# A graph layer on one core: node rows three chunks ahead, stage ends without GpSimd's drain, another order in the first messages chunk, and sum rows that start at 2e-9 and 1

## The chip, the core and the metric

The program runs on one core of a Trainium2 chip. A core has five engines: TensorE (PE), VectorE (DVE), ScalarE (ACT), GpSimd (POOL) and SyncE (SP, which here only issues DMAs and waits). They share an on-chip memory of 128 partitions and meet only through semaphores. The time is that of the device for one execution, in microseconds (us); less is better.

## What is computed

50,000 nodes with rows of 128 numbers and 50,000 edges, sorted by their end node `dst`. Two residual blocks follow each other, each with a layer norm and a ReLU ahead of it:

```
h = relu(layernorm(x));  x = x + attention(h)      # first block
h = relu(layernorm(x));  x = x + messages(h)       # second block

attention: xt = h @ W.T + bias (4 heads of 32)
           alpha = softmax over the edges of one dst of leaky_relu(a_src[src] + a_dst[dst])
           out[dst] = sum of alpha * xt[src]

messages:  z = relu(h[src] @ W1a + h[dst] @ W1b + b1)
           mask = sigmoid(z @ W2 + b2)
           seg[src] = sum of mask;  w = mask / (seg[src] + 1e-9)
           agg[src] = sum of w * h[dst];  deg[src] = number of edges
           emb = 0.5 * h + 0.5 * agg where deg > 0, else h
           out = relu(emb @ Wl + bl)
```

## The kernel before

The program has six blocks. A block is a piece of code for every engine; at its end each engine runs a drain instruction of its own and all engines meet in a barrier. In order: opening (L382), edges_sorted (L482, nothing is done when the edges come sorted, as here), nodes_in (L665), attention (L1097), messages (L1499) and nodes_out (L1753).

**nodes_in.** The nodes are cut into 39 chunks of 1280 rows (10 columns of 128) and a tail chunk of 80 rows, the edges, as 392 columns of 128, into 40 chunks of 10 columns. GpSimd gathers the dst node's x row of each edge (L703, 392 gathers of 128 rows) into one of five buffers. It waits before each chunk for `indexed` and for `e_stored`, the semaphore of SyncE's store of the chunk five before (L683, into the table by_dst). Node and edge chunks go through the engines in slots: slot n takes node chunk n and edge chunk n - LAG, with LAG = 2. For a slot, VectorE takes the statistics (L802 for edges, L814 and on for both), ScalarE normalizes, PE transposes and multiplies, and two slots later VectorE keeps the results (`keep`, L845 to L851, and `keep_scores`, L860 and L864). SyncE stores a node chunk's rows into two tables, by_src (132 wide) and node_pairs (260 wide), and both stores count up the one semaphore `stored`. During the body of slot 39's statistics VectorE also makes the marks of the edges, a run of small operations over 392 columns. Behind its last gather GpSimd waits for all of `stored` and then issues attention's first 14 picks (`first.pick`, L282, gathers from by_src); all this is still in the block of nodes_in. The semaphores of the two blocks ahead are cleared by SyncE at the start of this block.

**attention.** 28 chunks of 14 edge columns. GpSimd picks source rows (L282) three chunks ahead and puts finished rows into node_pairs (L1112). ScalarE zeroes a tile at the start (L1349), and SyncE writes it over the table `sums`, one row of 130 numbers per node: 128 for the sums, column D (128) for the sum of the masks, column D + 1 for the number of edges.

**messages.** 28 chunks of 14 edge columns. GpSimd gathers (`pick`, L1503) two chunks ahead and adds results to `sums` in memory (`add_two`, L1510), two adds and two picks in turn, and waits before each two adds until the adds before have landed (`added`). Before the adds of a chunk it waits for all five groups of ScalarE's copies out of PSUM (`v_kept`, L1679) and for the row numbers (`to_done`). VectorE scans the rows (L1611), matches the keys of the next chunk (`match`, L1575 and L1580, on rows that PE makes with `rows_of_keys`, L1692), forms the logits (L1633 to L1640), copies the indices of the chunk after the next (L1564, L1565) and forms the messages (L1645, L1646). The first two chunks and the last two are written out, the 24 between run in a loop.

**nodes_out.** 40 chunks again, ten buffers. SyncE loads sums and node rows up to eight chunks ahead and stores the result. VectorE's `scales` turns columns D and D + 1 of the sums and the norm's scale and bias into factors for a chunk four ahead, in three parts with a wait on the counter `step` between them; `mix` (L1779), `finish` (L1788) and `settle` (L1796) are VectorE's main work. GpSimd does nothing there.

`wait_apart` (L73 and L81 in the trace) is a wait that, in a loop, is followed by an increment of a counter of its engine's own.

## Time and profile before

| | us |
|---|---|
| median of 3 runs | 3139.48 |
| lowest and highest of them | 3133.77 and 3148.25 |
| the profiled execution | 3132.05 |
| its span in the trace | 3130.2 |
| GpSimd busy | 2165.4 (69%) |
| VectorE busy | 1948.1 (62%) |
| PE busy | 1294.9 (41%) |
| ScalarE busy | 1194.3 (38%) |

The mean granted clock of TensorE was 0.675 of full speed. The profile is of one execution, somewhat faster than the median. In its rows the engine's name is followed by the line of the code, the operation and the tiles that it writes and reads; `POOLq` or `SPq` is that engine's sequencer. The part in brackets is how long the engine was idle just before, and what ended the wait; `issue` means that the profile shows nothing that it waited for. A share of busy time is an average over blocks with different limits, so each block has to be read by itself.

### The profile page before, as it was taken

To read this page: it belongs to the slowest core of one execution; us is meant where nothing else is said; L and a number is where in the kernel's file an instruction comes from. 1 tells how busy PE (TensorE), PEld (TensorE's weight loads), DVE (VectorE), ACT (ScalarE), POOL (GpSimd) and SP (SyncE) were. 2 spreads that over 40 slices of the span, in tenths; PEclk is the share of its full clock that TensorE was granted. 3 is DMA by queue.
4 is the path that set the end of the run, shared out by engine and by line. 5 is a ranking of instruction groups with operands and counts; after the bars stand their busy time and mean duration, and the time that the engine had idled before them with its cause. 6 is when DMAs were issued, how large, how long until landed. Compare 5 with 4: busy or idle time off the path is not lost. (4 is left out here: it accounts for less than half of the span.)

```text
span 3130.2 us, 35666 instructions
## 1 busy us (share of the span) xinstructions
PE 1294.9 (41%) x8254; PEld 1179.0 (38%) x8254; DVE 1948.1 (62%) x5893; ACT 1194.3 (38%) x2705; POOL 2165.4 (69%) x1973
## 2 busy tenths in 40 slices
PE   5888886212311221112244344334323433331676
PEld 5778886111211221111244333233323332320555
DVE  6777766687687666767565445435444544431999
ACT  5777775333333333334222121122112121202887
POOL 6777775677777777777668888888888888863000
PEclk8888887555565556555566666566656665665999
DMA  6999996444444444444233333333434444433996
GB/s 210 313 317 322 318 314 241 140 136 132 157 142 132 141 144 143 131 131 132 96 79 62 62 62 61 62 63 61 62 61 75 78 82 81 75 34 92 307 326 200
DMA packets 332480, 451.82 MB, mean 144 GB/s; under 512 B 43206, under 2 KB 272128, under 8 KB 327390
## 3 DMA queue, kind: packets, MB, share of 16 engines
q1 hardware_dynamic: 216542, 312.63, 29.3%
q0 software_dynamic: 113088, 137.57, 23.0%
q10 hardware_dynamic: 2752, 0.60, 0.1%
q14 instruction: 71, 0.58, 0.1%
q8 instruction: 27, 0.44, 0.1%
HBM read 209.19 MB, written 261.01 MB: 150 GB/s over the span
## 5 line engine op out<-in xcount | busy, mean ns | idle before, releaser
L1510 POOL DMA_INDIRECT sums<-me_out,me_to x392 | 634.3, 1618 | 154.6 <-issue 114.8
L1503 POOL DMA_INDIRECT me_prod<-node_pairs,me_at x392 | 388.7, 992 | 136.1 <-issue 118.8
L282 POOL DMA_INDIRECT at_src<-by_src,src_at x392 | 374.8, 956 | 151.5 <-issue 117.9
L1112 POOL DMA_INDIRECT node_pairs<-at_out,put_at x392 | 387.9, 990 | 119.4 <-issue 119.4
L703 POOL DMA_INDIRECT dst_rows<-in_x_dram,in_dst_at x392 | 373.7, 953 | 132.7 <-issue 115.7
L1393 PE MATMUL at_ps_t<-ident,at_h 128*128 128x128 f32 x392 | 102.0, 404 | 776.4 <-ACT at_h L1366 684.0
L1393 PEld LDWEIGHTS at_ps_t<-ident,at_h 128*128 128x128 f32 x392 | 71.8, 211 | 792.8 <-ACT at_h L1366 792.3
L1714 PE MATMUL me_ps_q<-w_dst,me_turned 128*128 128x128 f32 x784 | 142.1, 345 | 378.4 <-DVE me_prod L1633 378.4
L1575 DVE SCALAR_TENSOR_TENSOR me_same<-me_ps_r,me_keys,upto 128x128 f32<-128x128 f32 x392 | 115.2, 347 | 273.2 <-PE me_ps_r L1692 273.1
L1714 PEld LDWEIGHTS me_ps_q<-w_dst,me_turned 128*128 128x128 f32 x784 | 130.6, 255 | 388.6 <-issue 383.5
L1725 PE MATMUL me_ps_v<-me_msg,me_same 128*128 128x130 f32 x784 | 173.3, 353 | 201.4 <-DVE me_msg L1646 201.4
L1725 PEld LDWEIGHTS me_ps_v<-me_msg,me_same 128*128 128x128 f32 x784 | 150.2, 263 | 209.5 <-issue 180.0
L1627 DVE TENSOR_TENSOR me_to<-me_to_f,me_spill 128x14 int32<-128x14 f32 x28 | 4.9, 173 | 344.3 <-DMA sums<-me_out,me_to 344.3
L1846 ACT ACTIVATE no_mixed<-no_x,no_small 128x128 f32<-128x128 f32 x391 | 165.7, 485 | 71.5 <-DVE no_small L1814 71.5
L983 PE MATMUL ps_a<-proj,turned 128*128 128x132 f32 (+1 forms) x782 | 175.3, 310 | 12.1 <-DVE pair_rows L851 9.9
L1667 ACT ACTIVATE me_turned<-me_ps_t 128x512 f32<-128x512 f32 x112 | 61.0, 544 | 312.1 <-PE me_ps_t L1703 311.5
L1673 ACT ACTIVATE me_held<-me_logit,b 128x14 f32<-128x14 f32 x28 | 7.7, 276 | 437.9 <-DVE me_logit L1640 437.9
L1277 DVE TENSOR_TENSOR at_out<-at_ps_p,b 128x512 f32<-128x512 f32 x112 | 67.4, 622 | 164.4 <-PE at_ps_p L1403 163.5
L984 PE MATMUL ps_b<-w_src,turned 128*128 128x128 f32 (+1 forms) x782 | 169.5, 303 | 0.0
L920 ACT ACTIVATE src_rows<-pair_rows,small 128x128 f32<-128x128 f32 x391 | 166.4, 488 | 0.5 <-DVE small L838 0.5
L1366 ACT ACTIVATE at_h<-at_out,at_small 128x128 f32<-128x128 f32 x392 | 153.8, 480 | 26.8 <-DVE at_small L1255 26.8
L1692 PE MATMUL me_ps_r<-ident,me_keys 128*128 128x128 f32 x392 | 88.4, 357 | 172.0 <-DVE me_cross L1580 156.5
(259 smaller groups left out, 4536.3 us busy)
## 6 DMA issues: line engine op xcount, KB each, us to landing
node_pairs<-pair_rows SPq DMA_DIRECT2D x39, 1300.0 KB
at_dst<-by_dst SPq DMA_DIRECT2D x28, 924.0 KB, 8.4
by_src<-src_rows SPq DMA_DIRECT2D x39, 660.0 KB
by_dst<-dst_rows SPq DMA_DIRECT2D x39, 660.0 KB
sums<-zeros SPq DMA_DIRECT2D x28, 910.0 KB
no_total<-sums SPq DMA_DIRECT2D x39, 650.0 KB, 7.2
h_rev<-at_h SPq DMA_DIRECT2D x28, 896.0 KB, 3.7
me_h<-h_rev SPq DMA_DIRECT2D x196, 128.0 KB, 2.1
```

Of the source, the lines that this page charges most:

```text
L282: pool.indirect_dma_start(self.rows[b][:, j, :], None, by_src[:, :], bass.IndirectOffsetOnAxis(self.at[b][:, j:j + 1], 0)).then_inc(self.p ...
L703: pool.indirect_dma_start(dst_rows[coming.buf][:, j, 0:D], None, x[:, :], bass.IndirectOffsetOnAxis(dst_at[coming.buf][:, j:j + 1], 0)).th ...
L920: ins = act.activation(src_rows[node.buf][0:p, j, 0:D], pair_rows[node.buf][0:p, j, 0:D], ACT.Relu, bias=s[0:p, 7, j:j + 1], scale=s[0:p, ...
L983: pe.matmul(ps_a[b][0:p, i * XT:(i + 1) * XT], turned[b][:, i, 0:p], k.proj[:, 0:XT], start=True, stop=True)
L984: ins = pe.matmul(ps_b[b][0:p, i * D:(i + 1) * D], turned[b][:, i, 0:p], k.w1_src[:, :], start=True, stop=True)
L1112: pool.indirect_dma_start(pairs[:, :], bass.IndirectOffsetOnAxis(put_at[b][:, j:j + 1], 0), out_rows[b][:, j, :], None, bounds_check=N - 1 ...
L1393: ins = pe.transpose(ps_t[:, i * P:(i + 1) * P], h_rows[b][:, EC - 1 - (j + i), :], k.ident[:, :])
L1503: pool.indirect_dma_start(prod[b][:, j, :], None, halves[:, :], bass.IndirectOffsetOnAxis(at_in[b][:, j:j + 1], 0)).then_inc(picked[b], 16)
L1510: pool.indirect_dma_start(sums[:, :], bass.IndirectOffsetOnAxis(at_out[b][:, i:i + 1], 0), out[b][:, i, :], None, compute_op=ALU.add).then ...
L1714: ins = pe.matmul(ps_q[g % 2][:, i * D:(i + 1) * D], turned[g % 2][:, i, :], k.w1_dst[:, :], start=True, stop=True)
L1725: ins = pe.matmul(into, same[b][:, j + i, :], msg[:, j + i, :], start=True, stop=not two)
L1846: ins = act.activation(mixed[ch.buf][0:p, j, :], x1[ch.buf][0:p, j, 0:D], ACT.Relu, bias=s[0:p, 5, j:j + 1], scale=s[0:p, 4, j:j + 1])
```

## The change

It has seven parts.

1. LAG is 3. Slot n takes node chunk n and edge chunk n - 3; there are 43 slots in place of 42.
2. The stores of by_src and of node_pairs have semaphores of their own, and GpSimd waits for those of by_src alone before it picks.
3. All six blocks are made with `no_gpsimd_drain=True`: GpSimd's drain is left out of the built program at each end; the other engines' drains and the barrier stay.
4. Semaphores are held to the end of the program, except those of nodes_in, which SyncE clears near the end of attention. The clears at the start of nodes_in stay.
5. The tile written over `sums` holds 2e-9 in column D and 1 in column D + 1 (three activations in place of one). Messages add twice the mask in column D and -0.5 in column D + 1.
6. In chunk 0 of messages, `match(1)` and `rows_of_keys(1)` come after the messages and their products, and GpSimd waits for a group of `v_kept` before each two adds and no longer for all five before the first. The clearing of xn[1] covers its last slot alone.
7. `scales` of nodes_out is two operations in its first part: the larger of column D + 1 and 0.5, times scale and bias, and the reciprocal of column D.

```diff
-LAG = 2
+LAG = 3
...
-    with nc.Block() as block:
+    with nc.Block(no_gpsimd_drain=True) as block:
...
-                    wait_apart(sp, k.sp_past, stored[ch.buf], 32 * ch.turn)
+                    wait_apart(sp, k.sp_past, src_stored[ch.buf], 16 * ch.turn)
+                    wait_apart(sp, k.sp_past, stored[ch.buf], 16 * ch.turn)
...
-                    for table, rows, width in ((by_src, src_rows, XT), (pairs, pair_rows, PAIR)):
-                        sp.dma_start(ch.rows(table, slice(0, width)), rows[ch.buf][part]).then_inc(stored[ch.buf], 16)
+                    sp.dma_start(ch.rows(by_src, slice(0, XT)), src_rows[ch.buf][part]).then_inc(src_stored[ch.buf], 16)
+                    sp.dma_start(ch.rows(pairs, slice(0, PAIR)), pair_rows[ch.buf][part]).then_inc(stored[ch.buf], 16)
...
             for h in range(NB):
-                wait_apart(pool, k.pool_past, stored[h], 32 * uses(h, NB))
+                wait_apart(pool, k.pool_past, src_stored[h], 16 * uses(h, NB))
             first.pick(pool, k, by_src, 0, 0)
...
             store_h(ECHUNKS - 1, 1)
-            sp.dma_start(sums[P * T:P * T + P, :], zeros[:, 0:AGG]).then_inc(zeroed, 16)
+            for sem in spent:
+                sp.sem_clear(sem)
+            sp.dma_start(sums[P * T:P * T + P, :], blank[:, 0, :]).then_inc(zeroed, 16)
...
-            act.activation(zeros[:, :], k.ones[:, 0:1].to_broadcast([P, EC * AGG]), ACT.Copy, scale=0.0).then_inc(cleared, 1)
+            one = k.ones[:, 0:1].to_broadcast([P, EC])
+            act.activation(blank[:, :, 0:D], one.unsqueeze(2).to_broadcast([P, EC, D]), ACT.Copy, scale=0.0)
+            act.activation(blank[:, :, D], one, ACT.Copy, scale=2e-9)
+            act.activation(blank[:, :, D + 1], one, ACT.Copy).then_inc(cleared, 1)
...
             def add_two(c, b, j):
 
+                wait_apart(pool, k.pool_past, v_kept, NV * c + (j + 1) // VG + 1)
                 wait_apart(pool, k.pool_past, added, 16 * (EC * c + j))
...
-                wait_apart(pool, k.pool_past, v_kept, NV * c + NV)
                 wait_apart(pool, k.pool_past, to_done, c + 1)
...
-            v.memset(xn[1][:, :, :], 0.0)
+            v.memset(xn[1][:, :, EC:SLOTS], 0.0)
...
-            v.memset(msg[:, :, D + 1:AGG], 1.0).then_inc(set_up, 1)
+            v.memset(msg[:, :, D + 1:AGG], -0.5).then_inc(set_up, 1)
...
-                v.tensor_copy(msg[:, :, D:D + 1], mask.unsqueeze(2))
+                v.tensor_scalar(msg[:, :, D], mask, 2.0, None, op0=ALU.mult)
...
                 if part == 0:
                     v.wait_ge(sum_in[ch.buf], 16 * (ch.turn + 1))
-                    v.tensor_scalar(s[0:p, 0, 0:n], a[0:p, 0:n, D], 1e-9, 2.0, op0=ALU.add, op1=ALU.mult)
-                    v.tensor_scalar(s[0:p, 1, 0:n], a[0:p, 0:n, D + 1], 1.0, -0.5, op0=ALU.min, op1=ALU.mult).then_inc(step, 1)
-                elif part == 1:
-                    v.wait_ge(step, STEPS * ch.c + 1)
-                    v.reciprocal(s[0:p, 3, 0:n], s[0:p, 0, 0:n])
-                    v.tensor_scalar(s[0:p, 2, 0:n], s[0:p, 1, 0:n], 1.0, None, op0=ALU.add).then_inc(step, 1)
-                elif part == 2:
-                    v.wait_ge(step, STEPS * ch.c + 2)
                     v.wait_ge(x_in[ch.buf], 16 * (ch.turn + Ahead.PIECES))
                     wait_past(v, norm_done, ch.c - (NB_OUT - 1))
-                    v.tensor_tensor(s[0:p, 4:6, 0:n], x[0:p, 0:n, D:HW].rearrange("p j two -> p two j"),
-                                    s[0:p, 2, 0:n].unsqueeze(1).to_broadcast([p, 2, n]), op=ALU.mult).then_inc(biased, 1)
+                    v.scalar_tensor_tensor(out=s[0:p, 4:6, 0:n], in0=a[0:p, 0:n, D + 1].unsqueeze(1).to_broadcast([p, 2, n]),
+                                           scalar=0.5, in1=x[0:p, 0:n, D:HW].rearrange("p j two -> p two j"),
+                                           op0=ALU.max, op1=ALU.mult).then_inc(biased, 1)
+                    v.reciprocal(s[0:p, 3, 0:n], a[0:p, 0:n, D]).then_inc(step, 1)
```

Parts 6 and 7 move instructions, which the rows of the built programs show. First VectorE in chunk 0 of messages; me_same and me_cross are what `match` writes, me_to the row numbers of chunk 0. Before:

```order
L1621 TENSOR_TENSOR me_to_f<-me_once,me_less 128x14
L1575 SCALAR_TENSOR_TENSOR me_same,me_cnt<-me_ps_r,me_keys,upto 128x128 x4
L1580 SCALAR_TENSOR_TENSOR me_cross,me_cross_cnt<-me_ps_r,me_keys,ones 128x128 x2
...
L1627 TENSOR_TENSOR me_to<-me_to_f,me_spill 128x14
L1633 TENSOR_TENSOR me_prod<-me_prod,me_ps_q 128x4x128
L1636 SCALAR_TENSOR_TENSOR me_prod<-me_prod,w 128x4x128
```

After the change:

```order
L1628 TENSOR_TENSOR me_to_f<-me_once,me_less 128x14
L1635 TENSOR_TENSOR me_to<-me_to_f,me_spill 128x14
L1641 TENSOR_TENSOR me_prod<-me_prod,me_ps_q 128x4x128
L1644 SCALAR_TENSOR_TENSOR me_prod<-me_prod,w 128x4x128
...
L1648 TENSOR_REDUCE me_logit<-me_prod 128x14
L1571 COPY me_keys<-e_key_rev 128x14
L1572 COPY me_at<-e_pick_rev 128x14
L1653 TENSOR_SCALAR me_msg<-me_held 128x14
L1654 TENSOR_TENSOR me_msg<-me_xn,me_held 128x14x128
L1582 SCALAR_TENSOR_TENSOR me_same,me_cnt<-me_ps_r,me_keys,upto 128x128 x4
L1587 SCALAR_TENSOR_TENSOR me_cross,me_cross_cnt<-me_ps_r,me_keys,ones 128x128 x2
```

Chunk 1's match, eight such rows, has moved from before chunk 0's products to behind its messages.

Then GpSimd in the loop of messages, at the second two adds of a chunk. An ISA or REGISTER_ALU row at L73 is a step of `wait_apart`. Before:

```order
L1503 DMA me_prod<-node_pairs,me_at 128x130 x2
L73 ISA
L1510 DMA sums<-me_out,me_to 50304x130 [waits me_added]
L1510 DMA sums<-me_out,me_to 50304x130
L1503 DMA me_prod<-node_pairs,me_at 128x130 x2
```

After the change:

```order
L1510 DMA me_prod<-node_pairs,me_at 128x130 x2
L73 REGISTER_ALU
L73 ISA [waits me_v_kept]
L1518 DMA sums<-me_out,me_to 50304x130 [waits me_added]
L1518 DMA sums<-me_out,me_to 50304x130
L1510 DMA me_prod<-node_pairs,me_at 128x130 x2
```

One wait, on `v_kept`, has come to stand ahead of the wait on `added`, with the same work before and behind it.

Last VectorE in a chunk of nodes_out, from `scales` on. Before:

```order
L1804 TENSOR_SCALAR no_small<-no_total 128x10
L1805 TENSOR_SCALAR no_small<-no_total 128x10
L1788 TENSOR_TENSOR no_total<-no_ps_y,bl 128x3x128
L1779 SCALAR_TENSOR_TENSOR no_mixed<-no_total,no_small,no_mixed 128x128 x3
L1808 RECIPROCAL no_small<-no_small 128x10
L1809 TENSOR_SCALAR no_small<-no_small 128x10
L1788 TENSOR_TENSOR no_total<-no_ps_y,bl 128x3x128
L1779 SCALAR_TENSOR_TENSOR no_mixed<-no_total,no_small,no_mixed 128x128 x3
L1814 TENSOR_TENSOR no_small<-no_x,no_small 128x20
```

After the change:

```order
L1818 SCALAR_TENSOR_TENSOR no_small<-no_total,no_x 128x20
L1821 RECIPROCAL no_small<-no_total 128x10
L1800 TENSOR_TENSOR no_total<-no_ps_y,bl 128x3x128
L1791 SCALAR_TENSOR_TENSOR no_mixed<-no_total,no_small,no_mixed 128x128 x3
L1800 TENSOR_TENSOR no_total<-no_ps_y,bl 128x3x128
```

Two small operations stand together where five stood in three places; the large ones keep their order.

## Rows read from the trace of the kernel before

**Rows 1.** The page, first part: busy us (share of the span) xinstructions.

```profile
PE 1294.9 (41%) x8254; PEld 1179.0 (38%) x8254; DVE 1948.1 (62%) x5893; ACT 1194.3 (38%) x2705; POOL 2165.4 (69%) x1973
```

**Rows 2.** Timeline of GpSimd: start us, us, engine, line, operation [idle before <-releaser].

```profile
328.82 0.95 POOL L703 DMA_INDIRECT dst_rows<-in_x_dram,in_dst_at  x1 [0.30 <-issue]
...
1840.01 2.07 POOL L1510 DMA_INDIRECT sums<-me_out,me_to  x1 [0.30 <-issue]
...
1846.88 1.63 POOL L1510 DMA_INDIRECT sums<-me_out,me_to  x1 [0.31 <-issue]
```

**Rows 3.** Timeline of GpSimd between nodes_in and attention.

```profile
534.21 0.95 POOL L282 DMA_INDIRECT at_src<-by_src,src_at  x1 [24.69 <-DMA node_pairs<-pair_rows]
...
550.54 0.95 POOL L282 DMA_INDIRECT at_src<-by_src,src_at  x1 [0.30 <-issue]
559.51 0.95 POOL L282 DMA_INDIRECT at_src<-by_src,src_at  x1 [8.01 <-POOLq L665]
```

**Rows 4.** Timeline of GpSimd in messages' chunks 0 and 1.

```profile
1603.40 0.95 POOL L1503 DMA_INDIRECT me_prod<-node_pairs,me_at  x1 [6.35 <-DVE me_at L1565]
...
1614.08 1.63 POOL L1510 DMA_INDIRECT sums<-me_out,me_to  x1 [8.47 <-ACT me_out L1679]
...
1659.34 1.63 POOL L1510 DMA_INDIRECT sums<-me_out,me_to  x1 [0.30 <-issue]
```

**Rows 5.** A stretch of nodes_out: busy us of engines, clock, DMA share, GB/s.

```profile
3000.00:3040.00 40.00, 28.17 (x194) 22.24 (x194) 39.79 (x133) 33.63 (x92) 0.00 (x0) 1.00 1.08 327
```

**Rows 6.** The blocks' own lines: ns min/median/max, first and last start us.

```profile
L482 POOLq DRAIN  x1: 34/34/34, 10.1 to 10.1; - x1
...
L665 POOLq DRAIN  x1: 18398/18398/18398, 540.2 to 540.2; - x1
L665 DVEq DRAIN  x1: 17/17/17, 540.3 to 540.3; - x1
...
L1097 POOLq DRAIN  x1: 8476/8476/8476, 1552.7 to 1552.7; - x1
...
L1499 POOLq DRAIN  x1: 5930/5930/5930, 2867.0 to 2867.0; - x1
```

**Rows 7.** Timeline of VectorE in nodes_in.

```profile
484.08 2.03 DVE L802 BATCH_NORM_STATS2 stats<-dst_rows 128x6 f32<-128x128 f32 x10 [1.61 <-DMA dst_rows<-in_x_dram,in_dst_at]
...
496.14 2.01 DVE L802 BATCH_NORM_STATS2 stats<-dst_rows 128x6 f32<-128x128 f32 x10
...
525.73 0.28 DVE L851 TENSOR_TENSOR pair_rows<-ps_b,b 80x128 f32<-80x128 f32 x1
```

**Rows 8.** Timeline of SyncE's queue at the end of nodes_in.

```profile
526.04 0.89 SPq L679 DMA_DIRECT2D by_src<-src_rows  x1
```

**Rows 9.** Waits in nodes_in: us in total, times, longest us.

```profile
POOL dst_rows L703 <- DMA by_dst<-dst_rows: 7.5, 12, 1.4
...
DVE stats L802 <- DMA dst_rows<-in_x_dram,in_dst_at: 37.8, 16, 5.8
```

**Rows 10.** Timeline of VectorE in messages' chunk 0.

```profile
1586.89 0.35 DVE L1575 SCALAR_TENSOR_TENSOR me_same<-me_ps_r,me_keys,upto 128x128 f32<-128x128 f32 x1 [7.47 <-PE me_ps_r L1692]
```

**Rows 11.** Timeline of ScalarE in messages' chunks 0 and 1.

```profile
1595.20 0.39 ACT L1667 ACTIVATE me_turned<-me_ps_t 128x256 f32<-128x256 f32 x1 [10.15 <-PE me_ps_t L1703]
...
1609.07 0.50 ACT L1679 ACTIVATE me_out<-me_ps_v 128x390 f32<-128x390 f32 x1 [5.91 <-PE me_ps_v L1727]
...
1640.31 0.50 ACT L1679 ACTIVATE me_out<-me_ps_v 128x390 f32<-128x390 f32 x1 [5.91 <-PE me_ps_v L1727]
```

**Rows 12.** Timeline of VectorE in nodes_out.

```profile
3007.37 0.21 DVE L1808 RECIPROCAL no_small<-no_small 128x10 f32<-128x10 f32 x1
...
3007.52 0.55 DVE L1788 TENSOR_TENSOR no_total<-no_ps_y,bl 128x384 f32<-128x384 f32 x1
...
3008.77 0.19 DVE L1814 TENSOR_TENSOR no_small<-no_x,no_small 128x20 f32<-128x20 f32 x1
3008.87 0.55 DVE L1788 TENSOR_TENSOR no_total<-no_ps_y,bl 128x384 f32<-128x384 f32 x1
```

More of the change, by code:

```diff
@@ L480, in edges_sorted @@
     passes = [(0, P, by_low), (1, T, by_dst)]
-    with nc.Block() as block:
+    with nc.Block(no_gpsimd_drain=True) as block:
         @block.gpsimd
@@ L663, in sections @@
         return parts + ([(P, slice(NC, NC + columns(edge)))] if edge else [])
-    with nc.Block() as block:
+    with nc.Block(no_gpsimd_drain=True) as block:
         @block.sync
@@ L1014, in _, with attention @@
             ins.then_inc(key_turned, 1)
-def attention(nc, m, k, e, first, x, by_src, by_dst, pairs, h_rev, sums, joint):
+def attention(nc, m, k, e, first, spent, x, by_src, by_dst, pairs, h_rev, sums, joint):
     TG = 4
@@ L1051, in attention @@
     turned = [m.sb(f"at_turned{i}", [P, TG, P]) for i in range(2)]
-    zeros = m.sb("zeros", [P, EC * AGG])
+    blank = m.sb("blank", [P, EC, AGG])
     ps_t = m.ps("at_ps_t")
@@ L1095, in attention @@
         m.sem("j_tails_out"), m.sem("j_summed"), m.sem("j_normed"), m.sem("j_h_kept"), m.sem("j_ready"))
-    with nc.Block() as block:
+    with nc.Block(no_gpsimd_drain=True) as block:
         @block.gpsimd
@@ L1497, in chunks_but_last @@
         body(ECHUNKS - 1, 1, ECHUNKS // 2 - 1, after=False)
-    with nc.Block() as block:
+    with nc.Block(no_gpsimd_drain=True) as block:
         @block.gpsimd
@@ L1621, in chunk @@
                 v.tensor_tensor(to_f[:, :], once[:, :], less[:, :], op=ALU.mult).then_inc(step, 1)
-                if after:
+                opening = isinstance(c, int) and c == 0
+                if after and not opening:
                     match(c + 1, 1 - b)
@@ L1698, in chunk @@
             def chunk(c, b, turn, after=True):
+                opening = isinstance(c, int) and c == 0
                 def turn_over(g):
@@ L1715, in chunk @@
                     ins.then_inc(q_done, 1)
-                    if g == 1 and after:
+                    if g == 1 and after and not opening:
                         rows_of_keys(c + 1, 1 - b)
@@ L1728, in chunk @@
                     ins.then_inc(v_done, 1)
+                if opening:
+                    rows_of_keys(c + 1, 1 - b)
             chunks_but_last(pe, chunk)
@@ L1750, in nodes_out @@
         m.sem("no_mul_done"), m.sem("no_y_done"), m.sem("no_res_done"))
-    STEPS = 2
-    with nc.Block() as block:
+    with nc.Block(no_gpsimd_drain=True) as block:
         @block.sync
@@ L1822, in body @@
                     v.wait_ge(norm_done, next_.c + 1)
+                    v.wait_ge(step, next_.c + 1)
                 for g in range(NGROUPS):
@@ L1924, in run @@
                 part(nc, m, k, *args)
-                if sem_ctx:
-                    spent.extend(m.taken)
-                else:
-                    early.close()
-        run(opening, e, src, dst, flag, coeffs, lin_weight, lin_bias, att_src, att_dst, w1, b1, w2, b2, wl, bl, sem_ctx=early)
-        run(edges_sorted, e, flag, by_low, by_key, sem_ctx=early)
-        with ExitStack() as middle:
-            first = First(Mem(nc, middle))
-            run(nodes_in, e, first, joint, x, by_src, by_dst, pairs, spent)
-            run(attention, e, first, x, by_src, by_dst, pairs, h_rev, sums, joint)
+                return m.taken
+        spent = run(opening, e, src, dst, flag, coeffs, lin_weight, lin_bias, att_src, att_dst, w1, b1, w2, b2, wl, bl, sem_ctx=early)
+        spent += run(edges_sorted, e, flag, by_low, by_key, sem_ctx=early)
+        with ExitStack() as middle:
+            first = First(Mem(nc, middle, outer))
+            spent = run(nodes_in, e, first, joint, x, by_src, by_dst, pairs, spent, sem_ctx=middle_sems)
+            early.close()
+            run(attention, e, first, spent, x, by_src, by_dst, pairs, h_rev, sums, joint)
+        middle_sems.close()
         with ExitStack() as late:
```

12 lines of the change are left out of this document (7 added, 5 removed).

## The prediction

> **What bounds the kernel now.** I read the busy shares first: GpSimd is the busiest engine with 69% [rows 1], and between its indirect DMAs stand issue gaps of 0.30 us that nothing outside it makes [rows 2]. So from the first gather to the last add the time is GpSimd's chain of indirect DMAs, and only two things shorten it: real gaps in that chain (anything over 0.6 us in its timeline), and what lies before and after it. I then went through the gaps. The large ones stand at the borders of stages. Between the last gather of nodes_in and attention's first pick GpSimd waits 24.69 us, and 14 picks later another 8.01 us for its own sequencer [rows 3]. In messages it waits 6.35 us for the indices of chunk 2 and 8.47 us for ScalarE's copy of chunk 0's sums [rows 4]. After GpSimd's last add the chain goes through the drain of the messages stage to nodes_out, where VectorE is busy 39.79 of 40 us [rows 5] and sets the pace alone. The sum below is made against the profiled execution (3132.05 us, span 3130.2 us), which lies 7.4 us under the median of 3139.48.
>
> **The drains.** The rows of the blocks' ends show what GpSimd's drain takes: 18.40 us at nodes_in (begun at 540.2 while its own picks still ran to 551.5, so 7.1 us behind them), 8.48 us at attention, 5.93 us at messages [rows 6]. Every other engine is through with its own by then, VectorE at 540.3 [rows 6]. The drain at edges_sorted, where GpSimd has issued nothing, takes 0.03 us [rows 6], and at it and at opening's nothing is to be had. Attention's drain is followed by the barrier and the messages stage, whose first pick comes after it by the same steps in either kernel: **8.5 us**. I take all of it, since the kernel waits for the landing of all its puts by semaphores before the drain; the low end is 6. At messages the drain stands between the landed adds and SyncE's first load for nodes_out: **5.9 us**. Here nothing of GpSimd follows, so nothing can take its place.
>
> **The end of nodes_in.** With node rows three chunks ahead, the slot that holds the last node chunk takes the sums of an edge chunk whose gather ended one chunk earlier. In the trace VectorE's statistics of two neighbouring edge chunks start at 484.08 and 496.14, and the first of the two waits for its gather [rows 7]; so the tail chunk's rows, kept from 525.73 on [rows 7], are kept 12.06 us earlier. GpSimd no longer waits for the pair rows. They are issued right behind the by_src rows and are twice their width, and theirs is the landing that ended the 24.69 us; between 1 and 4 of the 8.2 us from SyncE's issue of by_src at 526.04 [rows 8] to the pick at 534.21 [rows 3] are theirs by their share of the bytes, I take 3. Against that stands the start: the rows of an edge chunk are stored one slot later, and GpSimd's gather into the same buffer waits for that. Such waits cost 7.5 us in 12 places before, 1.4 us the longest [rows 9]. Later on the distance is the same as before, since the slots themselves run one gather earlier; but at the first chunks VectorE has not yet won the 12 us. Of its 37.8 us of waits for gathers [rows 9] it can give up some, the rest GpSimd pays. I take 2 us, from 0 to 6. The first pick thus comes at 534.21 - 12.06 - 3 + 2 = 521.2. The burst of 14 takes 16.33 us from first to last start, and 1.26 more to the next [rows 3]: 538.7. Without the drain the barrier goes by VectorE, which was done at 540.3 and has a slot more but starts them earlier; if it is not one bit sooner, the pick after the barrier starts at 541.2. I take 540.0 in place of 559.51 [rows 3]: **19.5 us**, of it 7.1 to 8 for the drain. The low end is 12 (waits at the start of 6, and VectorE's end later than now), the high end 22.
> In attention the picks lead the puts by three chunks in both kernels, and the stage then runs at GpSimd's pace; the fill of the blank rows in three ScalarE activations in place of one stands before ScalarE's first work there, which waits for VectorE, so I cost it at nothing (0.5 us if that cover is gone). SyncE's clears of the old semaphores go past its last store of attention, where it waits anyway: nothing.
>
> **The first chunk of messages.** In the trace PE makes the key rows of chunk 1 in the middle of chunk 0's products, and VectorE matches them before it may touch chunk 0's products: 7.47 us of wait, then the match from 1586.89 to 1595.6, 8.7 us [rows 10]. ScalarE's last turn of chunk 0 waits 10.15 us for PE, to 1595.20 [rows 11]. Without that it comes at some 1586.3, by the pitch of the turns ahead of it: 8.9 us earlier, and with it logits, masks and sums. The first copy of sums ends at 1609.57 [rows 11], so at 1600.7 after the change, and its group is now enough for the first pair of adds. GpSimd itself is free for it at 1614.08 - 8.47 - 6.35 = 1599.3 [rows 4], its wait for chunk 2's indices being gone by the same shift, 8.9 us against 6.35. The adds start at 1600.7 in place of 1614.08: 13.4 us. Groups follow each other by some 1.1 us and a pair with its picks takes 4.5, so the later groups are in time. The price: chunk 1's match now follows chunk 0's messages, and chunk 1's adds are due 13.4 us before their 1659.34 [rows 4], at 1645.9. Chunk 1's first copy of sums begins at 1640.31 [rows 11], 5.6 us ahead of that; if the whole match (8.7 us) came on top, GpSimd would wait 3.1 us. I take 1, since VectorE waits for PE ahead of its next match. **12.4 us**, from 8 (the shift being 6 and not 8.9) to 14.
>
> **The finer waits.** GpSimd gets one more wait, counter step and register step for each of six pairs a chunk in 24 looped chunks, 144 in all; queued behind each are the adds and picks of the chain that bounds the stage. What a wait costs there is not plain. The first gather of a chunk in nodes_in has two waits and takes 0.95 us like its neighbours; the first add of a looped chunk has three and takes 2.07 where the next first-of-pair has one and takes 1.63 [rows 2]. A pair now has two, as the gather has: I take 0, and keep (2.07 - 1.63) / 2 = 0.22 us each, 32 us in all, as a rival.
>
> **nodes_out.** Of VectorE's five small operations a chunk, the time to count is from start to start, since the next begins before the one before it has ended: the pair at 3007.37 holds up its successor by 0.15 and the one at 3008.77 by 0.10 [rows 12]; with the pair at L1804 and L1805 taken like the first, together 0.40 us. After the change one product on 20 columns (0.10) and a reciprocal (0.13) stand in their place, 0.23. By 40 chunks: **7.0 us**, nearly all on the path, since VectorE has no idle time there. The DMA share of 1.08 [rows 5] speaks for a lower end: if the transfers bound the middle of the stage, only half is left (3.5); they run chunks ahead, so I don't take it. The high end is 9, with the start of the stage. The Trainium skill's VectorE: DVE Perf Modes, "The DRAIN you can't avoid", says that the next operation doesn't start until the pipe is empty, so that each operation costs its whole duration. By that rule the five would cost about twice what the starts show, the edit 14 to 18 us, and the kernel would end some 7 to 11 us under my forecast. The trace here disagrees: the operation after the one at 3008.77 starts 0.10 us later although that one lasts 0.19 [rows 12], so the rule gets no chance of its own.
>
> **Sum.** 19.5 + 8.5 + 12.4 + 5.9 + 7.0 = 53.3 us. 3132.05 - 53.3 = 3078.8 for a run like the profiled one, and 7.4 more for the median: **3086**. The low ends give 12 + 6 + 8 + 5.9 + 3.5 = 35.4 (3104), the high ends 22 + 8.5 + 14 + 5.9 + 9 = 59.4 (3080). The three runs of before span 14.5 us, so a median wanders by some more: my own range is 3072 to 3107.
>
> **Rivals.**
> *The drain's work only moves.* Descriptors may still be on their way when GpSimd's last instruction is recorded as ended; then the first GpSimd instruction of the next stage waits as long as the drain did. For it: 7.1, 8.5 and 5.9 us can't be a fixed cost, as the 0.03 us at edges_sorted show [rows 6]. Against it: before attention's drain all its puts had landed, and picks ran back to back in the same queue without such a stop. It would cost 8.0 + 8.5 again (nodes_out has no GpSimd work): 3103. (The Trainium skill's Perfetto Trace Analysis, "DMA Instruction — SWDGE (GPSIMD)", says that the recorded end is when the last descriptor is written, not when data has moved; no row here shows what the drain waits for.)
> *The finer waits cost.* 32 us as above: 3118, still faster, with adds of 1.8 us where 1.63 stood.
> *The lead gives nothing.* GpSimd's waits for by_dst stores at the first chunks eat the slot that was won, 12 us: 3098.
> *Slower: stores one slot later stall every gather.* If VectorE doesn't win its slot at all, because its pace of 12.06 us is PE's and not the gathers', then each of the 35 gather chunks that reuse a buffer waits for its store. It decides the sign at 53.3 / 35 = 1.5 us a chunk, and gives a slower kernel by over 0.5% from (53.3 + 15.7) / 35 = 2.0 us: over 3155. Against it: 1.4 us was the longest such wait [rows 9], and VectorE's waits for gathers show that it is the one that waits.
> *The reorder does nothing,* since chunk 1 pays it all back and the drains weren't on the path: within 0.5%.
>
> **Chances.** My forecast 0.71; drains moved 0.09; lead gives nothing 0.08; finer waits cost 0.07; little or nothing 0.03; stalls at every gather 0.02. The range holds the first three: 3072 to 3107. A change under 0.5% (15.7 us) can't be told from none here. Faster by more has all but the last two and some of the waits' case: 0.93; same 0.05; slower 0.02.
>
> **What would show it.** In the changed kernel's profile: no idle time of 8 us between GpSimd's 14 picks and the next ones, and these at about 540 (right), or one long first pick (drain moved). A first pick at about 521. Waits for by_dst stores of under 10 us in all; 20 would mean the lead is paid back. Messages' first adds with no 6 and 8 us of wait ahead of them, and under 2.5 us of wait before chunk 1's adds. First-of-pair adds of 1.63 us in the loop; 1.8 would mean that waits cost. nodes_out at 5.96 us a chunk in place of 6.13. Wrong in the whole: any new wait of GpSimd that comes once a chunk.

## The result

The changed kernel takes 3118.78 us (median of 8 runs, 3114.75 to 3128.92) against 3139.64 (8 runs of before in the same comparison, 3131.59 to 3148.25). The ratio is 0.9946, with a 95% interval of 0.9932 to 0.9960: 21 us are gained, 0.5%, where 53 were forecast. The profiled execution of the changed kernel took 3122.65 us, 3.9 more than its median, and that of before took 7.6 less than its own.

The first rows of its page (busy time, share of the span, instructions):

```profile
span 3120.9 us, 35990 instructions
...
PE 1297.3 (42%) x8254; PEld 1190.2 (38%) x8254; DVE 1942.1 (62%) x5782; ACT 1195.2 (38%) x2708; POOL 2166.0 (69%) x1973
```

GpSimd's work is the same to a microsecond. What differs is where it stands idle. I cut both spans at the same seven events, all starts of instructions:

| from one event to the next | before | changed |
|---|---|---|
| start to attention's second 14 picks | 559.5 | 580.7 |
| to messages' first pick | 1002.6 | 995.1 |
| to messages' first add | 52.0 | 37.9 |
| to chunk 26's first add | 1175.5 | 1175.2 |
| to the last add | 73.8 | 78.9 |
| to SyncE's first load of nodes_out | 9.8 | 3.7 |
| to the end | 257.1 | 249.5 |
| span | 3130.2 | 3120.9 |

Five stretches went as forecast. The first one became 21 us longer and not 19.5 shorter, and the stretch of the last adds grew by 5 us. These are two single executions. Executions of one kernel differ mainly in this first stretch, and by the estimate given with the experiment on the lead some 11 of the 21 us are such scatter. In that first stretch, the rows of GpSimd that answer to [rows 3]:

```profile
546.48 0.95 POOL L705 DMA_INDIRECT dst_rows<-in_x_dram,in_dst_at  x1 [0.30 <-issue]
563.13 0.95 POOL L282 DMA_INDIRECT at_src<-by_src,src_at  x1 [15.70 <-DMA by_src<-src_rows]
...
579.46 0.95 POOL L282 DMA_INDIRECT at_src<-by_src,src_at  x1 [0.30 <-issue]
580.72 0.95 POOL L282 DMA_INDIRECT at_src<-by_src,src_at  x1 [0.30 <-issue]
```

The 8.01 us for its own sequencer are gone, and the picks run back to back over the end of the block. But the last gather of nodes_in starts at 546.48, where the one of before started at 508.5. The waits of GpSimd (us in total, times, longest) answer to [rows 9]:

```profile
POOL dst_rows L705 <- DMA by_dst<-dst_rows: 47.9, 17, 7.7
POOL sums L1518 <- DMA sums<-me_out,me_to: 29.9, 12, 2.6
POOL at_src L282 <- DMA by_src<-src_rows: 15.7, 1, 15.7
...
POOL sums L1518 <- ACT me_out L1689: 7.6, 18, 2.4
```

By_dst stores now hold it up for 47.9 us, up to 7.7 at a time, in place of 7.5. In messages the two long waits of [rows 4] are gone; in its timeline GpSimd goes from its picks straight to the first add, 37.9 us behind the first pick:

```profile
1575.80 1.00 POOL L1510 DMA_INDIRECT me_prod<-node_pairs,me_at  x1 [2.45 <-DVE me_at L1572]
...
1612.47 0.95 POOL L1510 DMA_INDIRECT me_prod<-node_pairs,me_at  x1 [0.30 <-issue]
1613.73 1.63 POOL L1518 DMA_INDIRECT sums<-me_out,me_to  x1 [0.30 <-issue]
```

In the last two chunks, where adds stand alone, GpSimd is idle for 2.5 us before a pair, in place of the 2.0 of the kernel before:

```profile
2800.88 1.56 POOL L1518 DMA_INDIRECT sums<-me_out,me_to  x1 [2.46 <-DMA sums<-me_out,me_to]
2802.74 1.56 POOL L1518 DMA_INDIRECT sums<-me_out,me_to  x1 [0.30 <-issue]
2806.75 1.56 POOL L1518 DMA_INDIRECT sums<-me_out,me_to  x1 [2.45 <-ACT me_out L1689]
```

And VectorE in nodes_out, to be held against [rows 12]: the two small operations take 0.23 us from the first start to that of their successor, and a chunk 5.93 us:

```profile
3000.40 0.19 DVE L1818 SCALAR_TENSOR_TENSOR no_small<-no_total,no_x 128x20 f32<-128x20 f32 x1
3000.50 0.21 DVE L1821 RECIPROCAL no_small<-no_total 128x10 f32<-128x10 f32 x1
3000.63 0.51 DVE L1800 TENSOR_TENSOR no_total<-no_ps_y,bl 128x384 f32<-128x384 f32 x1
...
3006.33 0.19 DVE L1818 SCALAR_TENSOR_TENSOR no_small<-no_total,no_x 128x20 f32<-128x20 f32 x1
```

### The profile page after: what moved, and what is told of

Same layout as the page of the kernel before. It is cut to its first block and busy times, and to the rows that moved or that the text cites. A ratio compares the mean times of both kernels' runs of the same rounds, so it can differ in the third digit from the quotient of the medians.

```text
span 3120.9 us, 35990 instructions
## 1 busy us (share of the span) xinstructions
PE 1297.3 (42%) x8254; PEld 1190.2 (38%) x8254; DVE 1942.1 (62%) x5782; ACT 1195.2 (38%) x2708; POOL 2166.0 (69%) x1973
## 3 DMA queue, kind: packets, MB, share of 16 engines
q0 software_dynamic: 113088, 137.57, 21.9%
## 5 line engine op out<-in xcount | busy, mean ns | idle before, releaser
L1689 ACT ACTIVATE me_out<-me_ps_v 128x390 f32<-128x390 f32 (+1 forms) x140 | 66.5, 475 | 241.2 <-PE me_ps_v L1739 194.8
```

## Where the time went: VectorE's code is fetched again at every turn of a loop

VectorE's waits in nodes_in have a new group, of which the kernel before has only 1.2 us:

```profile
DVE stats L579 <- issue: 33.6, 8, 5.1
DVE stats L804 <- DMA dst_rows<-in_x_dram,in_dst_at: 31.4, 10, 8.6
```

33.6 us of idle time without a cause that the profile knows, in front of statistics of node rows. In the timeline they all stand at one point of the loop (two of the turns, start and us, idle time before in brackets):

```profile
209.52 0.20 DVE L866 TENSOR_TENSOR dst_rows<-e_scores,proj_bias 128x40 f32<-128x40 f32 x1
213.33 1.26 DVE L579 BATCH_NORM_STATS2 stats<-pair_rows 128x6 f32<-128x128 f32 x6 [3.61 <-issue]
219.46 0.87 DVE L579 BATCH_NORM_STATS2 stats<-pair_rows 128x6 f32<-128x128 f32 x4 [4.87 <-issue]
220.25 2.02 DVE L804 BATCH_NORM_STATS2 stats<-dst_rows 128x6 f32<-128x128 f32 x10
...
283.73 1.26 DVE L579 BATCH_NORM_STATS2 stats<-pair_rows 128x6 f32<-128x128 f32 x6 [3.52 <-issue]
289.71 0.87 DVE L579 BATCH_NORM_STATS2 stats<-pair_rows 128x6 f32<-128x128 f32 x4 [4.72 <-issue]
```

The instruction at 209.52 is the last of the loop's body; the branch back is at 209.60. VectorE then does nothing for 3.61 us, does six statistics, and stops again for 4.87 us between two statistics of one tile, for which no semaphore is waited. A wait for data can't cut such a row in two; missing instructions can. The DMA view of the loop's time, from 220 to 480 us, shows what the kernel before does not have in that window at all, packets of an instruction queue, q14 (packets, MB, share of 16 engines):

```profile
q14 instruction: 17, 0.14, 0.2%
```

There are 17 such packets of 8 KB, in bursts at the loop's turns; around the turn shown they start at 210.08, 211.38 and 217.57. So the theory was: VectorE's loop of nodes_in no longer stays in its instruction memory, each turn waits for its code, VectorE loses 8.5 us a turn, and the edge rows that it finishes late are stored late, for which GpSimd waits. The loop is the same 265 instructions (at 64 bytes, 16.6 KB) in both kernels. Only its place moved: with three chunks of lead and the other edits it starts at 35.88 KB of VectorE's code and not at 36.62.

(The Trainium skill's Runtime: NRT & Kernel Launch, "Instruction fetch mechanics", says that a taken branch whose target isn't in the window of the instruction memory waits for a fetch by DMA. The trace agrees: 3.61 and 4.87 us here. The 64 bytes an instruction follow from the same section's 256 instructions in 16 KiB.) The packets of 210.08, 211.38 and 217.57 themselves took 0.3 to 0.5 us each; what else the two stops consist of, no run shows.

## Experiments

**The place of the code alone.** In e1 fourteen instructions are added to the changed kernel in the branch of edges_sorted for unsorted edges, which this input never enters:

```diff
                 v.wait_ge(back, 16 * len(passes))
+                for _ in range(14):
+                    v.memset(at[:, :], 0.0)
```

> The changed kernel with 14 small memsets of VectorE added in the branch of edges_sorted that sorted edges never enter: they are never executed, and only move VectorE's later code by 0.9 KB, so that its loop of nodes_in stands where it stood before the change. Theory A (code): the loop of VectorE lay in one block of fetched code too many, its turns cost it some 8.5 us each (33.6 us without a cause in the changed kernel's trace), and GpSimd's 47.9 us of waits for by_dst stores follow from that. Then VectorE's idle time without a cause falls under 3 us, GpSimd's by_dst waits to 5 to 15 us, attention's first pick comes at 522 to 532 in place of 563, and the median falls from 3119 by 30 to 38 us to about 3085. Theory B (lag): the stores come one slot too late by the order of the slots alone. Then nothing moves: 3119, first pick at 563.

Measured: 3091.38 us, ratio 0.9855 (0.9831 to 0.9879). Only VectorE's code has moved, and the packets of q14 between 220 and 480 us are gone, so they carry VectorE's code; what is left is one of another queue:

```profile
q8 instruction: 1, 0.02, 0.0%
```

Of GpSimd's waits these two are left in nodes_in:

```profile
POOL dst_rows L707 <- DMA by_dst<-dst_rows: 14.7, 18, 6.1
POOL at_src L282 <- DMA by_src<-src_rows: 11.5, 1, 11.5
```

The timeline of VectorE behind the same branch back:

```profile
210.98 2.03 DVE L581 BATCH_NORM_STATS2 stats<-pair_rows 128x6 f32<-128x128 f32 x10 [0.33 <-issue]
```

And that of GpSimd at attention's first and fifteenth pick:

```profile
526.63 0.95 POOL L282 DMA_INDIRECT at_src<-by_src,src_at  x1 [11.52 <-DMA by_src<-src_rows]
...
544.21 0.95 POOL L282 DMA_INDIRECT at_src<-by_src,src_at  x1 [0.30 <-issue]
```

VectorE waits 0.33 us behind the branch, the by_dst waits fall from 47.9 to 14.7 us, and attention's second picks start at 544.2. Instructions that are never run have made the kernel 28 us faster, a little less than the 30 to 38 expected. They move VectorE's code of the later blocks too, but there the stretches of e1 and of the changed kernel are within 1 us of each other, so the gain is nodes_in's.

The same the other way round, e2: 116 of them in the kernel before, so that its loop starts at 43.88 KB, which is 35.88 and 8.

> The kernel before with 116 such memsets in the same branch that isn't entered (7.25 KB), so that VectorE's loop of nodes_in stands at the same place within 8 KB as in the changed kernel; nothing that is executed is changed. Theory A: code fetches of 8 KB appear at each turn of the loop, VectorE is idle without a cause for 15 to 35 us, attention's first pick comes 10 to 30 us later than 534, and the median is 3150 to 3170. Theory B: no difference, 3140.

Measured: 3168.08 us, ratio 1.0094 (1.0067 to 1.0121), 31 us more than before. The first pick comes at 571.9, 38 us later and not 10 to 30. Its instruction packets from 220 to 480 us are like those of the changed kernel:

```profile
q14 instruction: 19, 0.16, 0.2%
```

So is VectorE's idle time without a cause in nodes_in, 34.1 us where the changed kernel has 33.6:

```profile
DVE stats L581 <- issue: 34.1, 8, 5.3
```

And GpSimd waits for the by_dst stores:

```profile
POOL dst_rows L705 <- DMA by_dst<-dst_rows: 38.8, 18, 7.7
```

**How sharp it is.** e7 and e8 have 6 and 9 such instructions in the changed kernel, and one execution each, the profiled one.

> The changed kernel with 6 instructions in the branch that isn't entered: VectorE's loop of nodes_in (16.6 KB) starts at 36.25 KB of its code. Of the starts seen so far 35.75, 36.62 and 36.75 were good, 35.88 and 43.88 bad. Theory A (a loop is bad when it touches four blocks of 8 KB; the border of a block then lies between 36.31 and 36.44): bad, with code fetches at each turn, some 34 us of VectorE's idle time without a cause, time near 3119. Theory B (any shift from 35.88 helps): good, near 3091.

> The same with 9 instructions, loop start at 36.44 KB, three instructions further on. Theory A: good, no code fetches in the loop of nodes_in, time near 3091. If it is bad as well, the border isn't where theory A puts it.

Measured: e7 3123.33 us, e8 3092.2 us. In e8 there is one packet, of another queue, and no such idle time. In e7 there are 18, here from its DMA view of 220 to 480 us:

```profile
q14 instruction: 18, 0.15, 0.2%
```

and VectorE's waits have the group again:

```profile
DVE stats L581 <- issue: 37.3, 5, 9.5
```

Three instructions make 31 us, of which 29 are there by the first pick (562.8 against 533.7). Good starts of this loop are 35.75, 36.44, 36.62 and 36.75 KB, bad ones 35.88, 36.25 and 43.88. This is what one expects if code is held in blocks of 8 KB with a border at 36.31 to 36.44 and the loop is good as long as it touches three blocks: of 16.6 KB it touches four when it starts within the last 0.56 KB of a block. With blocks of 16 KB, which the same section of the Trainium skill gives, the loop at 43.88 would have been good, so here the measurement decides for 8. Why a loop that touches four blocks of 8 KB is fetched again, no run shows.

Attention's loop of VectorE (338 instructions, 21.1 KB) tries the rule at other places. By the rule it touches three blocks only when it starts within the first 2.9 KB of one, and the borders near it lie some 48 KB further on, at about 84.4. It starts at 84.50 KB in e6 and 84.69 in e1, and each has 4 packets of q14 between 640 and 1500 us; it starts at 83.00 (before), 83.81 (changed), 84.38 (e8) and 90.25 (e2), and they have 29, 29, 29 and 31. From the DMA views of that window, e1 and then e2:

```profile
q14 instruction: 4, 0.03, 0.0%
```

```profile
q14 instruction: 31, 0.25, 0.1%
```

The one of e2 would lie in two blocks of 16 KB, so it too speaks for 8.

**The lead of three chunks.** e3 is the changed kernel with LAG = 2, e4 the kernel before with LAG = 3:

```diff
-LAG = 3
+LAG = 2
```

> The changed kernel with LAG = 2 again, all else as changed. VectorE's loop of nodes_in then starts at 36.75 KB of its code, close to the 36.62 of the kernel before. Both theories: GpSimd's by_dst waits are some 7 us again, no idle time without a cause at the loop's turns, first pick at about 531, attention's second picks at 549, and the median at about 3087. Against the shifted kernel it tells what the lead of three chunks is worth by itself: theory A says that this one is up to 12 us slower than the shifted one, theory B that it is 30 us faster.

> The kernel before with LAG = 3 and nothing else. Its loop of VectorE starts at 35.75 KB, where the changed kernel's is (35.88). Theory A and theory B both: GpSimd waits some 45 us for by_dst stores and the first pick comes at about 566; with the drain behind it the median is about 3165. If it is instead at or under 3140, neither the place of the code nor the lag explains the changed kernel.

Measured: e3 3100.94 us, ratio 0.9880 (0.9854 to 0.9905); e4 3128.91 us, ratio 0.9973 (0.9959 to 0.9986). In e4 I was wrong: its loop starts at 35.75 KB, two instructions ahead of the changed kernel's, and that is the good side. So the lead by itself slows nothing; by the medians it gives 8 us in the kernel before (e4; 4 to 13 by the interval) and 10 in the changed one (e3 against e1). That e3 is slower than e1 by up to 12 is what theory A said; its median is 14 us over the 3087 that both expected. In e3 GpSimd waits 29.77 us for the first pick, in e1 11.52, but part of the slot is paid back in waits for by_dst stores (14.7 us in e1, 20.6 in e4, 11.0 in e3). The row of e3's first pick, from GpSimd's timeline:

```profile
543.37 0.95 POOL L282 DMA_INDIRECT at_src<-by_src,src_at  x1 [29.77 <-DMA by_src<-src_rows]
```

A single trace can't show what the lead gives: e4's first pick comes at 533.8, where that of before comes at 534.2. Six kernels have a good place of the code and the same instructions in nodes_in:

| | waits for by_dst stores | first pick |
|---|---|---|
| e6 | 12.3 | 525.2 |
| e1 | 14.7 | 526.6 |
| e5 | 18.1 | 528.7 |
| e12 | 23.1 | 534.6 |
| e11 | 20.3 | 535.6 |
| e9 | 21.0 | 536.3 |

So one execution differs from the next by up to 11 us in this stretch, and the later picks go with longer waits for by_dst stores. An estimate that is free of it takes each kernel's gain in median against its own runs of before, less the gains of its six other stretches. By it the stretch up to the second picks is 16 to 21 us shorter in e1, e5, e9, e11 and e12, 10 longer in the changed kernel, and 28 longer in e2.

**The finer waits.** In e5, on top of e1, GpSimd waits per group in chunk 0 only:

```diff
             def add_two(c, b, j):
-                wait_apart(pool, k.pool_past, v_kept, NV * c + (j + 1) // VG + 1)
+                if isinstance(c, int) and c == 0:
+                    wait_apart(pool, k.pool_past, v_kept, NV * c + (j + 1) // VG + 1)
...
+                if not (isinstance(c, int) and c == 0):
+                    wait_apart(pool, k.pool_past, v_kept, NV * c + NV)
                 wait_apart(pool, k.pool_past, to_done, c + 1)
```

> The shifted kernel (e1) with the waits of GpSimd on the copied groups put back to one for all five groups ahead of a chunk's adds, in every chunk but chunk 0. The last two chunks have adds alone, each pair waiting for the landing of the pair before it: 2.0 us of idle time before a pair in the kernel before, 2.5 in the changed one. Theory A: the second wait adds 0.45 us to each of the 13 or 14 pairs that wait for a landing, since it stands between the landing and the issue; in the loop it is hidden. Then the idle time before these pairs is 2.0 again, the time from chunk 26's first add to the last add falls from 79.8 to about 74 us, and the median by 5 to 6 us, to about 3086. Theory B (the gap comes from the memory side and would differ anyway): no difference.

Measured: 3085.29 us, ratio 0.9840 (0.9815 to 0.9865). The pairs of the last chunks wait 2.0 us again, but chunk 1 now waits for all its groups. From GpSimd's timeline in e5, the first add of chunk 1 and of a pair of chunk 27:

```profile
1627.52 1.63 POOL L1521 DMA_INDIRECT sums<-me_out,me_to  x1 [3.08 <-ACT me_out L1694]
...
2811.79 1.56 POOL L1521 DMA_INDIRECT sums<-me_out,me_to  x1 [2.05 <-DMA sums<-me_out,me_to]
```

From chunk 26's first add to the last one it takes 73.5 us in place of 79.8 in e1. The wait before the first pair of either chunk is 2.5 to 2.8 us with or without the finer waits; before the 12 others it is 2.1 at the mean with one wait and 2.5 with two (before and changed; 2.0 and 2.6 in e5 and e1): the second wait costs 0.4 to 0.5 us where a pair waits for a landing. In the loop the first add of a pair takes 1.62 us at the median with two waits as with one, and the stretch from the first add to chunk 26's takes 1175.2 and 1175.9 us (changed, e1) against 1175.5 (before), so there it is free. Chunk 1's adds come 48.1 us behind chunk 0's where 45.2 were needed; in e12 the first two chunks have the finer waits and the others don't (`c < 2` in both conditions above). After what was expected stands chunk 1's first add:

> The shifted kernel with the finer waits in chunks 0 and 1 of messages, and one wait for all five groups in the others. In e5, where chunk 1 had the coarse wait, its adds came 48.1 us behind chunk 0's; in e1, with finer waits, 45.2. Expected: 45.2 again, and from chunk 26's first add to the last one 73.5 as in e5, so 3 us under e5 and 6 under e1 by these stretches; median 3080 to 3086, the lowest of all. If chunk 1's adds still come 48 us behind, the 2.9 us in e5 weren't the coarse wait's.

```profile
1630.69 1.63 POOL L1521 DMA_INDIRECT sums<-me_out,me_to  x1 [0.30 <-ACT me_out L1694]
```

Measured: 3082.41 us (5 runs, 3079.62 to 3090.37), ratio 0.9826 (0.9812 to 0.9840), the lowest of all. Chunk 1 is 45.3 us behind chunk 0 (1585.4 to 1630.7), the end takes 74.2. It is 55 us under the kernel before in its own comparison, and 36 under the changed one by the medians. Chunk 1's adds are 2.8 us earlier than in e5, as expected. Whether the kernel is faster than e5 by that, neither the two medians show (3 us apart, the intervals overlap) nor the stretches: from the first add to chunk 26's it is 1175.6 against 1177.0, and the end takes 74.2 against 73.5.

**The drains.** e6 is e1 with `nc.Block()` in all six blocks.

> The shifted kernel with GpSimd's drain back at the end of all six blocks and nothing else. VectorE's loop of nodes_in starts at 36.62 KB, clear of the bad place. Theory A (the drains were on the path and their work isn't done elsewhere): attention's second picks come 7 to 8 us later behind the first ones, 8 us more at the end of attention, 6 at the end of messages; about 21 us in all, 3112. Theory B (some of it only moved): under 12 us.

Measured: 3109.9 us, ratio 0.9911 (0.9894 to 0.9928), 18.5 us over e1. In GpSimd's timeline at the end of nodes_in the old wait of 8.01 us is back:

```profile
541.50 0.95 POOL L282 DMA_INDIRECT at_src<-by_src,src_at  x1 [0.30 <-issue]
550.47 0.95 POOL L282 DMA_INDIRECT at_src<-by_src,src_at  x1 [8.02 <-POOLq L668]
```

From first to fifteenth pick it is 25.3 us in place of 17.6, through attention 1003.1 in place of 994.8, and from the last add to SyncE's first load 9.7 in place of 3.8: 21.9 us in the three places, 18.5 by the medians. The drains' time was lost and nothing takes it over. It also bounds parts 4 and 5 of the change, which no run tries alone: e6 has them and takes 1003.1 us through attention, the kernels without them 1002.6 (before), 1002.7 (e4) and 1003.4 (e2).

**The order in messages' chunk 0.** e9 is e5 with `match(1)` and `rows_of_keys(1)` where they were in the kernel before.

> The kernel of e5 (changed, shifted, coarse waits behind chunk 0) with chunk 1's match and key rows back in the middle of messages' chunk 0; the finer waits of chunk 0 stay. My theory: the reorder gives the 13.4 us by itself. Then GpSimd waits again for chunk 2's indices and for chunk 0's first copy, the adds start about 52 us after messages' first pick in place of 38.0 (less up to 4 us, since the first pair now waits for one group and not for five), and the median is 10 to 14 us over e5: about 3097. Rival: the gain came from the finer waits of chunk 0; then the adds start 42 us or less after the first pick and the time is within 5 us of e5.

Measured: 3096.66 us, ratio 0.9859 (0.9837 to 0.9880), 11 us over e5. GpSimd's two waits are back in its timeline:

```profile
1587.19 0.95 POOL L1512 DMA_INDIRECT me_prod<-node_pairs,me_at  x1 [4.17 <-DVE me_at L1577]
...
1594.20 1.63 POOL L1521 DMA_INDIRECT sums<-me_out,me_to  x1 [4.80 <-ACT me_out L1692]
```

The adds start 46.5 us behind the first pick, in place of 38.0 and of 52.0 before. So the reorder is worth 8.5 us of the 14 at this point. How the other 5.5 are shared between the finer waits and the shorter clearing of xn[1], no run shows. The wait for the indices is 4.17 us here where [rows 4] has 6.35, but it is 4.17 in e4 too, which has neither edit and whose adds start 49.6 us behind the first pick, so that part may be neither's.

**The store that GpSimd waits for.** e10 is e5 with a wait for `stored` behind the one for `src_stored`.

> The kernel of e5 with GpSimd waiting again for the stores of both tables, by_src and node_pairs, before attention's first picks. My term of 3 us (1 to 4): the first pick comes 1 to 4 us later behind the tail chunk's keep, the median at about 3088. Rival: the by_src rows land last anyway or as late as the pairs, and nothing moves (3085).

Measured: 3088.28 us, ratio 0.9839 (0.9813 to 0.9866), which can't be told from e5. What the store costs is read from VectorE's keep of the tail chunk to GpSimd's first pick, in e10:

```profile
521.71 0.28 DVE L856 TENSOR_TENSOR pair_rows<-ps_b,b 80x128 f32<-80x128 f32 x1
...
527.84 0.95 POOL L282 DMA_INDIRECT at_src<-by_src,src_at  x1 [14.16 <-DMA node_pairs<-pair_rows]
```

The same in e5:

```profile
523.12 0.28 DVE L855 TENSOR_TENSOR pair_rows<-ps_b,b 80x128 f32<-80x128 f32 x1
...
528.73 0.95 POOL L282 DMA_INDIRECT at_src<-by_src,src_at  x1 [10.51 <-DMA by_src<-src_rows]
```

That is 6.1 us with both stores and 5.6 with by_src alone, so the pair rows' store costs 0.5 us and not 3, and less than the 1 to 4 that I expected. That the wait in brackets is 3.6 us longer in e10 says nothing about it: it begins at the end of GpSimd's gathers, and is 10.5 to 15.2 us in the six kernels of the table above, which all wait for by_src alone. In the kernel before the distance was 8.5 us ([rows 7] and [rows 3]). It is 7.2 in e3 (two chunks of lead, by_src alone) and 6.2 in e4 (three chunks, both stores), so most of what the changed kernel gains here came with the lead.

**The scales of nodes_out.** e11 is e5 with five small operations in three parts, of the old shapes; two of them multiply by one or add zero.

> The kernel of e5 with five small operations in three parts again for nodes_out's scales, of the shapes of the kernel before (two of them now only copy or multiply by one). By starts they cost 0.40 us a chunk against 0.23 (and 0.21 less was measured a chunk, 5.93 against 6.14): nodes_out takes 7 to 8.5 us more, 3093. By the rule that each operation costs its whole duration it would be 14 to 18 us: 3100 or more.

Measured: 3095.11 us, ratio 0.9852 (0.9827 to 0.9877). From SyncE's first load to the end it takes 257.3 us in place of 249.5, 7.8 us more, and in VectorE's timeline two of the old operations cost 0.16 us by their starts again:

```profile
3003.32 0.17 DVE L1821 TENSOR_SCALAR no_small<-no_total 128x10 f32<-128x10 f32 x1
3003.40 0.17 DVE L1822 TENSOR_SCALAR no_small<-no_total 128x10 f32<-128x10 f32 x1
3003.48 0.55 DVE L1805 TENSOR_TENSOR no_total<-no_ps_y,bl 128x384 f32<-128x384 f32 x1
```

## Why the prediction was wrong, step by step

The forecast was 3086 us with a range of 3072 to 3107, and 3118.78 came. The kernel that it describes exists: it is e1, at 3091.38, which differs in instructions that are never run. Against its forecast by profiles (3078.8) the changed one is 44 us off and not 33, since one of the two profiled executions was fast for its kernel and the other slow.

- **The end of nodes_in: 19.5 us forecast; 21 us lost in the profiles, some 10 by the medians.** The step that failed is "Later on the distance is the same as before, since the slots themselves run one gather earlier". It took the time of VectorE's slots as given by their instructions, and these had changed neither in number nor in kind. Their code had moved by 12 instructions, and the loop lay in one block of code too many. With that taken away the stretch is 15.3 us shorter in e1's profile and 16 to 21 by the estimate from medians: a first pick at 526.6 where I said 521.2, 525 to 536 in the six profiles, and the rest as I said, down to 1.26 us between the bursts. The waits for by_dst stores, of which I allowed 2 us more, are 5 to 16 us longer than the 7.5 of the one profile of before; how much of that is scatter stays open. The term of 3 us for the pair rows' store was wrong: it is worth 0.5 (e10). That the distance from the last keep to the first pick shrank by 2.9 us all the same is luck, since most of it came with the lead.
- **The rival "stores one slot later stall every gather"** described what is seen, 47.9 us of waits in a stage of 35 such chunks, 1.4 a chunk against the 1.5 from which I said that it decides the sign. It was given 2 in 100, and its cause was put wrong: not PE's pace, and not the slot. With LAG = 3 and the code in a good place it doesn't happen (e1, e4); without LAG = 3 and the code in a bad place it does (e2).
- **The drains: 8.5 and 5.9 us forecast, and 7 to 8 at nodes_in.** Right: attention 7.5 (8.3 in e6), the end of messages 6.1 (5.9 in e6), nodes_in 7.7. The rival that their work only moves is out.
- **Messages' chunk 0: 12.4 forecast, 14.0 measured** to the first add, and the expected 1 us of wait at chunk 1 didn't come. The size was right in part by luck: the reorder, to which I gave all 13.4, gives 8.5 by itself (e9), and the rest came from what the sum had at nothing.
- **The finer waits: 0 forecast, 5 to 6 us lost.** I put their price in the loop, where it is nothing, and left out the last two chunks, in which GpSimd's issue waits for landings and a second wait stands on the path: 0.4 to 0.5 us for each of 12 pairs. The rival of 32 us named 3118, and 3118.78 came, but that is chance: first-of-pair adds in the loop are 1.62 us and not 1.8, and the loop is not longer.
- **nodes_out: 7.0 forecast, 7.6 measured** (7.8 in e11). The shown terms, 0.17 us by 40 chunks, make 6.8. By the rule that each operation costs its whole duration it would have been 14 to 18; the trace disagrees in both kernels. The section of the Trainium skill that the prediction names for this rule excepts an operation that isn't held, which starts earlier, so it is the prediction's reading of it that is refuted.

The code's place (28 us by the medians) and the finer waits at the end (5 to 6) together are 33 to 34 us, and 32.8 lay between forecast and result. The other stretches missed by 2 us or less each, partly against each other.

## What to carry to other kernels

When a change adds or removes instructions ahead of a long hardware loop, ask where the loop's code comes to lie: look in the trace for packets of the engine's instruction queue inside the loop and for idle time without a cause behind its branch, in the kernel before as well, and if there is some, shift the code by a few instructions in a branch that isn't taken. A term that rests on an engine's pace "being the same as before" is an assumption to be tried with one run, not a fact. A second wait on an instruction is free where its engine is busy, and costs where the engine waits for a landing.

## What was not expected of the hardware

Three instructions' distance, 192 bytes, in the place of a loop of VectorE of 16.6 KB makes 31 us in this kernel (e7 against e8). In the changed kernel it is some 8.5 us at each of four turns, at a DMA share of 0.7 to 0.9 around them. The fetches were of 8 KB. In attention's loop they make no difference: that stretch takes 995.1 us in the changed kernel and 994.1 in e8, with 29 packets each, and 994.8 in e1 with 4. GpSimd hardly waits for VectorE there; in the kernel before, its waits for VectorE's at_out come to 0.9 us.
